# Two buffers for layer 1's projection weights, and aggregated q by way of GpSimd's DMA queue

**Profile.** How to read it: one execution, slowest core, us unless ns; L and a number is a source line. 1 busy time by engine, 2 the same in 40 slices (tenths; PEclk the granted TensorE clock), 3 DMA queues, 4 the chain that set the end, 5 groups by cost and what they waited for, 6 DMA issues and landing times.

```text
span 586.3 us, 7793 instructions; the slowest of 8 cores (577.2 to 586.3 us)
## 1 busy us (share of the span) xinstructions
PE 538.2 (92%) x3140; PEld 331.0 (56%) x3140; DVE 361.4 (62%) x498; ACT 213.0 (36%) x371; POOL 34.7 (6%) x39
## 2 busy tenths in 40 slices
PE   0899999999999999999999929972999999999996
PEld 0344566666666666876554416441656666465652
DVE  4442677667766776775322467982602389989766
ACT  0310555555555555755220511330133612311200
POOL 0457200100000003000000000000000000000000
PEclk9999999999999999999999959995999999999999
DMA  8694600100000000000004352677577562673005
GB/s 245 168 325 181 188 1 1 37 1 1 0 1 2 2 0 1 1 1 1 1 1 81 90 145 57 170 193 194 122 163 190 162 171 52 154 197 86 0 1 143
DMA packets 39251, 51.75 MB, mean 88 GB/s; under 512 B 18224, under 2 KB 33072, under 8 KB 38832
## 3 DMA queue, kind: packets, MB, share of 16 engines
q1 hardware_dynamic: 38064, 49.16, 31.8%
q10 hardware_dynamic: 1152, 2.10, 1.3%
HBM read 37.02 MB, written 14.22 MB: 87 GB/s over the span
## 4 chain that ended last, share of the span: by engine, by line
PE 82%; DMA 8%; SPq 4%; DVE 3%; issue 1%; ACT 1%; POOL 0%; DVEq 0%
PE bank L595 11%; PE bank L567 10%; PE bank L546 10%; PE scores L691 10%; PE bank L665 9%; PE bank L556 8%; PE scores L707 6%; PE bank L584 5%; PE bank L537 5%; SPq L494 3%; DMA w_sb<-in_w 3%; DMA image<-img 3%; PE bank L634 2%; PE bank L647 2%; DMA u<-in_x 1%; PE bank L653 1%
## 5 line engine op out<-in xcount | busy, mean ns | idle before, releaser
L595 PE MATMUL bank<-x,w_sb 128*128 128x512 f32 x192 | 90.8, 623 | 22.1 <-DMA w_sb<-in_w 21.6
L982 DVE TENSOR_REDUCE neg_max<-scores 128x1 f32<-128x1024 f32 x64 | 78.2, 1224 | 42.4 <-PE scores L691 40.8
L715 ACT ACTIVATE probs<-scores,neg_max 128x1024 f32<-128x1024 f32 x64 | 71.4, 1116 | 38.6 <-DVE neg_max L982 36.7
L691 PE MATMUL scores<-k_st,q_st 128*128 128x512 f32 x256 | 80.1, 435 | 0.6 <-ACT probs L715 0.6
L595 PEld LDWEIGHTS bank<-x,w_sb 128*128 128x128 f32 x192 | 37.2, 200 | 65.0 <-issue 64.5
L1042 DVE SCALAR_TENSOR_TENSOR acc<-pad,dw_kv_sb,acc 128x1024 f32<-128x1024 f32 x48 | 61.3, 1277 | 18.6 <-ACT acc L715 18.6
L556 PE MATMUL bank<-ident,probs 128*128 128x128 f32 x512 | 66.3, 272 | 0.5 <-DVE k_st L967 0.5
L556 PEld LDWEIGHTS bank<-ident,probs 128*128 128x128 f32 x512 | 59.3, 141 | 7.6 <-DVE k_st L967 0.7
L546 PE MATMUL bank<-u,wqk_sb 128*128 128x512 f32 x128 | 59.3, 612 | 3.3 <-ACT u L715 3.3
L567 PE MATMUL bank<-pt,vy 128*64 128x256 f32 x512 | 58.8, 382 | 0.6 <-DVE pt L987 0.6
L665 PE MATMUL bank<-feat,wproj_sb 128*128 128x512 f32 x128 | 58.5, 593 | 0.0
(11 more groups left out here) (80 smaller groups left out, 474.2 us busy)
## 6 DMA issues: line engine op xcount, KB each, us to landing
im<-image SPq DMA_DIRECT2D x96, 161.0 KB, 5.1
image<-img SPq DMA_DIRECT2D x8, 648.0 KB, 4.5
fused<-made_w SPq DMA_DIRECT2D x8, 576.0 KB, 3.6
wc<-fused SPq DMA_DIRECT2D x24, 192.0 KB, 4.4
w_sb<-in_w SPq DMA_DIRECT2D x4, 768.0 KB, 8.2
u<-in_x SPq DMA_DIRECT2D x4, 512.0 KB, 6.2
wqk_sb<-in_w0qk SPq DMA_DIRECT2D x4, 512.0 KB, 9.2
x<-in_x SPq DMA_DIRECT2D x1, 2048.0 KB, 10.9
```

The costliest lines, as they stand in the source:

```text
L595: last = mm(b[:], w1_sb[:, k, t, :], x1[:, k, h * HALF:(h + 1) * HALF], start=(k == 0), stop=(k == CB - 1))
L691: last = mm(scores[hd][:, h * HALF:(h + 1) * HALF], q_st[:, j % 2, hd, qb * P:(qb + 1) * P], k_st[:, j % 2, hd, part, h * HALF:(h + 1) * H ...
L715: return nc.scalar.activation(dst, src, func, **kw)
L982: v.tensor_reduce(neg_max[:, n % 4:n % 4 + 1], scores[n % 2][:], AX_X, ALU.max, negate=True)\
```

**Old kernel.**

| what | value |
|---|---|
| median of 3 runs | 587.61 us |
| profiled execution | 588.11 us, span 586.3 us (slowest core; the others from 577.2) |
| PE (TensorE) busy | 538.2 us, 92% |
| DVE (VectorE) busy | 361.4 us, 62% |
| ACT (ScalarE) busy | 213.0 us, 36% |
| POOL (GpSimd) busy | 34.7 us, 6% |
| P1 matmuls (L595) | 90.8 us busy, 22.1 us idle before, 21.6 of it for the DMA that fills w_sb |
| granted clock of PE, 340 to 360 / 360 to 380 us | 0.67 / 1.00 |
| granted clock of PE, 400 to 420 / 420 to 440 us | 0.72 / 1.00 |
| DMA of one set of weights, issue to landing | median 8.2 us |
| DMA of mixed / of q_agg, issue to landing | median 6.0 / 4.0 us |

**Reference program.**

```python
# layer 0
u = (x - mean) * rsqrt(var + 1e-5) * gn_weight + gn_bias
q, k, v = split(qkv_w @ u + qkv_b)                   # 8 heads, 64 channels each
x = x + out_w @ (softmax(q^T k * CH**-0.5) v) + out_b
# layer 1
qkv = w_qkv @ x                                      # 1536 x 512, the weights "w1"
agg = conv1x1(conv5x5_depthwise(qkv, w_dw), w_pw, groups=192)
q, k, v = heads of 8 channels of concat(qkv, agg)    # 64 heads of qkv, 64 of agg
q, k = relu(q), relu(k); v = [v, 1]
out = (v k^T) q ; out = out[:-1] / (out[-1:] + 1e-15)
return x + w_proj @ out
```

**Patch.**

`w1_sb` gets a second buffer and `w1_in` a second semaphore. The weights of sets 0 and 1 are loaded at the start; the load of set j + 2 is issued after the last product of set j, into that set's buffer. `vb_rows` moves to the memory that is freed after layer 0. The two transfers of a step QB, out to `mixed` and back to `q_agg`, with the wait between them, leave the sync engine's program and stand at the end of GpSimd's, in a loop of their own.

```diff
@@ tiles @@
-        w1_sb = sb("w1_sb", [P, CB, 3, P])
+        w1_sb = sb("w1_sb", [P, 2, CB, 3, P])
...
-        vb_rows = sb("vb_rows", [P, C])
...
+            vb_rows = sb0("vb_rows", [P, C])
@@ semaphores @@
-        w1_in, wproj_in, out_sent = sem("w1_in"), sem("wproj_in"), sem("out_sent")
+        w1_in = [sem(f"w1_in{i}") for i in range(2)]
+        wproj_in, out_sent = sem("wproj_in"), sem("out_sent")
@@ sync @@
-            sp.dma_start(w1_sb[:], w1[0]).then_inc(w1_in, 16)
+            for j in range(2):
+                sp.dma_start(w1_sb[:, j], w1[j]).then_inc(w1_in[j], 16)
...
-                if step[0] == "P1" and step[2:] == (2, 1) and step[1] + 1 < SETS:
+                if step[0] == "P1" and step[2:] == (2, 1) and step[1] + 2 < SETS:
                     sp.wait_ge(product, products(step))
-                    sp.dma_start(w1_sb[:], w1[step[1] + 1]).then_inc(w1_in, 16)
+                    sp.dma_start(w1_sb[:, step[1] % 2], w1[step[1] + 2]).then_inc(w1_in[step[1] % 2], 16)
...
-                elif step[0] == "QB":
-                    j = step[1]
-                    sp.wait_ge(pc_read, QIMAGES[j] + 1)
-                    sp.dma_start(mixed[j].rearrange("q p b -> p q b"),
-                                 mix[QIMAGES[j] % 2].rearrange("p (q b) -> p q b", b=BLOCKS)).then_inc(mixed_out, 16)
-                    sp.wait_ge(mixed_out, 16 * (j + 1))
-                    sp.dma_start(q_agg[j], mixed[j].rearrange("q p b -> (q p b)").rearrange("(p t) -> p t", p=P))\
-                        .then_inc(q_agg_in[j], 16)
@@ tensor @@
-                        pe.wait_ge(w1_in, 16 * (j + 1))
+                        pe.wait_ge(w1_in[j % 2], 16 * (j // 2 + 1))
...
-                        last = mm(b[:], w1_sb[:, k, t, :], x1[:, k, h * HALF:(h + 1) * HALF],
+                        last = mm(b[:], w1_sb[:, j % 2, k, t, :], x1[:, k, h * HALF:(h + 1) * HALF],
@@ gpsimd, at its end @@
+            for step in STEPS:
+                if step[0] == "QB":
+                    j = step[1]
+                    pool.wait_ge(pc_read, QIMAGES[j] + 1)
+                    pool.dma_start(mixed[j].rearrange("q p b -> p q b"),
+                                 mix[QIMAGES[j] % 2].rearrange("p (q b) -> p q b", b=BLOCKS)).then_inc(mixed_out, 16)
+                    pool.wait_ge(mixed_out, 16 * (j + 1))
+                    pool.dma_start(q_agg[j], mixed[j].rearrange("q p b -> (q p b)").rearrange("(p t) -> p t", p=P))\
+                        .then_inc(q_agg_in[j], 16)
```

**Effect.** The kernel now needs 3.6% less time.

The ratio to the kernel before is 0.9644 (95% interval 0.9582 to 0.9707), so about 567 us against 587.8; the profiled execution took 568.14 us, with a span of 566.0 us.

The account below looks back on a forecast made before the run. TensorE was taken as the bound, stopping twice for the next set's weights; removing the stops (21.6 us) and the clock lost behind them (5.1) gave 587.6 - 26.7 = 560.9, predicted as 561 us, range 556 to 567.

Parts of the forecast that it names:

- the weight buffers: TensorE between 337 and 419 us: a second buffer removes both weight stops, 21.6 us, and 5.1 us of lost clock, 26.7 together.
- the move of aggregated q: Sync engine's queue: the wait for its store leaves; it held the next image's store by about 1 us; given 0.
- The clock behind the stops: TensorE's first eight matmuls after each stop: 6.26 and 6.09 us instead of 3.60; removing this gives 2.66 + 2.49 = 5.1 us.
- VectorE in between: VectorE's reads of TensorE's banks: about 3.5 us late at the first, losing 2 to 3 us; 26.6 us earlier at the second.
- mostly recovered: At VectorE's second read it would be ready at about 387.5 us against 414.10, so most of the 2 to 3 us returns.
- the images that pass through DRAM depend on TensorE and move ahead with it: Image stores and reads through DRAM: they follow TensorE's earlier times; no loss was put in the sum.

**Why the forecast was right, and what its size left out.**

The forecast was 561 us, in a range of 556 to 567, with the weight buffers giving 26.7 us and the move of aggregated q nothing. The kernel came out 3.6% faster, about 567 us: the direction and the main cause were right, and some 6 us of the gain are missing. Below, PC(n) is TensorE's convolution of image n, which reaches it by twelve reads from DRAM.

**The cause.** The kernel is faster because TensorE no longer stops twice for the next set's weights. Those stops took 18.6 to 21.6 us per core before, 21.6 on the slowest, and are zero after. The forecast counted only these two between 337 and 419 us, and that reading was wrong by one: on the same core TensorE also stopped 2.12 us for image 1 in PC(1), at 382 us, which is gone after the change, too. With the buffers alone, on the two cores whose clock was never cut, layer 1 took 236.1 us from its first full product to the end, against 257.1 to 265.1 before; with the queue moved alone it took 258.3 to 263.5.

**The clock behind the stops** was forecast at 5.1 us and is there: the eight matmuls took 6.26 and 6.09 us after a stop and take 3.60 now; the granted clock at 340 to 360 and 400 to 420 us was 0.67 and 0.72. On core 5 it is now 1.00 at 340 to 360 us, and 0.83 at 400 to 420, where the waits for image 3 stand. The Trainium skill ("TensorE: Matmul & The Clock Gate", "Part 1: The HAM clock gate") has TensorE fall from 2.4 to 1.2 GHz after idling; the trace agrees, with a granted clock of 0.50 at 346 to 352 us, at the end of the first stop and behind it, and 6.26 us where 3.60 is the time at full clock.

**VectorE in between.** That VectorE comes late to the first product of v and k (VK) was seen, and sized at 2 to 3 us; it is 1.52 + 0.32 = 1.84 us, on every core. But it was then said to be mostly recovered and left out of the sum, which was wrong: before, core 5 took 86.1 us from layer 1's first full product to PC(2); less its stops (18.64), the clock behind them (5.27 + 5.24 - 2 x 3.43 = 3.65; at full clock the next matmul starts 3.43 us after the first of eight) and one wait for an image (0.51) that is 63.3, and with the 1.84 added 65.1, and 65.1 was measured. On five of the eight cores the granted clock fell right behind these 1.8 us of idling (to 0.50 at 358 to 360 us on core 0), and PC(1) started another 1.7 us later (28.6 us after PC(0), against 26.9 on the other three).

**The step that failed** is that "the images that pass through DRAM depend on TensorE and move ahead with it". Image 3 did not move ahead far enough. From PC(2) to PC(4) a core took 39.3 us before, and up to 46.2 after, which is 6.8 more: on the slowest core PC(3) waited 2.12 + 2.08 us for image 3, and the low clock behind the waits cost another 2.3 (0.25 + 1.29 + 0.78 on the three groups of matmuls that follow). Two things meet there.

First, the slack that the stop itself had given is gone. In both kernels a load of 768 KB of weights goes out right in front of image 3's store, in the same queue, and the store is slow: it landed in 8.1 to 9.1 us on the eight cores before and in 9.4 to 10.5 after. Before, those were set 2's weights, TensorE stood still for them, and PC(2), which frees the buffer of the reads, began 14.3 to 15.5 us after the store's issue; the reads waited for PC(2) alone and started 1.61 us after its beginning on every core. Now they are set 3's, nothing waits for them, and PC(2) begins 2.5 to 5.8 us after the store's issue. The reads wait for the store, 3.0 to 5.6 us longer than for their buffer, and their lead over PC(3) shrank from 14.7 us to 9.1 to 11.6. Second, aggregated q (`mixed` in the diff) is stored from GpSimd's queue at the moment at which its data is ready, which is in the midst of these reads: the longest read took 7.3 to 10.9 us, against 5.3 to 7.4 with two buffers and aggregated q behind them. On the two cores on which it went out 0.2 and 0.3 us ahead of the first read the longest took 10.9 and 10.8 us, and on the six on which it went out 0.2 to 2.3 us behind it, 7.3 to 9.7.

With aggregated q put back on the sync engine PC(3) didn't wait on the two cores whose clock was never cut, one of which had a lead of only 9.05 us, where two cores of the full change with leads of 9.1 us waited 3.5 and 4.2. With the weights of set 3 issued behind the reads it didn't wait on two such cores, with leads of 14.3 and 14.7; on the first of them aggregated q's store went out 5 us behind the first read, and the longest took 6.7 us. The short lead without aggregated q's traffic rests on that one core, so the share of each of the two is not settled. Over all executions, the cores with a granted clock of 0.99 or more had mean spans of 558.9 us and 558.5 us in these two kernels (six cores each), against 562.2 in the full change (32 cores). That the other cores' transfers play a part isn't excluded, but beside cores slowed to 0.81 such cores of the full change still had 561.6. A timed ratio for either is not to be had from these runs.

So the move of aggregated q, which was given 0 us in the forecast, is worth nothing by itself (258 to 263 us of layer 1, as before), and beside the buffers it very likely has a share in the 6.8 us that image 3 costs the slowest core. The Trainium skill ("DMA: Bandwidth & Descriptors", "Issuing engines are not separate DMA queues") has transfers from all issuing engines run on the same 16 DMA engines and interleave. The traces fit that, though they don't show the interleaving itself: reads issued from the sync engine landed up to 10.8 us after their issue on core 5 while GpSimd's transfer ran, and within 6.5 us without it.

**The sum, for the slowest core** (core 0 before, core 5 after): 586.3 - 21.6 (stops) - 5.5 (clock behind them, 6.26 + 6.09 - 2 x 3.43) - 2.1 (a wait for image 1 that went away) + 1.8 (VectorE) + 6.8 (image 3) + 1.9 (layer 1 begins later on this core) - 1.3 (from PC(4) to the end, 132.96 against 131.69) = 566.3, against 566.0 measured. The terms are good to a few tenths each. The forecast took the stops from the core on which they were longest; the mean span of the eight cores fell by 19.5 us. The later beginning of layer 1, 1.1 us in the mean, lies within the 3.5 us by which the cores of one execution differ in it, and no run tells its cause.

**What to carry to other kernels.**

When a second buffer takes a stop away, everything behind the stop is pulled forward, but each queue only as far as its own chain of waits allows. So redo the sum for every transfer that had slack because of the stop (image 3's store took 8 to 9 us before as well, and the stop hid it), with what now stands in front of it in its queue and beside it on other queues. A prefetch needn't go out as soon as its buffer is free: the one here is issued 60 us ahead of its use and in front of a store that is needed in 20. And moving a transfer to an idle engine's queue also moves it in time: it goes out when its data is ready, here 8.5 us earlier (395.04 us against 403.56 on the same core with the queue put back), among the reads that were urgent.

**What the runs showed of the hardware.**

- Right behind 1.8 us of idling in two pieces the granted clock fell to 0.50 for a while on five of eight cores and not on three, though all eight idled alike: the price was 1.7 us or nothing.
- The granted clock was cut to 0.81 for 158 to 163 us (139 and 140 where the kernel's end came first) on two cores at a time (0 and 1, 2 and 3, 4 and 5, 6 and 7) while the others had 1.00. With the buffers alone, cores 4 and 5 had spans of 557.0 and 560.1 us and cores 6 and 7 588.1 and 586.6.
- A store of 648 KB behind a load of 768 KB in one queue landed in 8.1 to 10.5 us in the kernels before and after, on all their cores, where the median store of the slowest core landed in 4.5 and 3.4 us. With that load moved behind it, it landed in 7.4 and 8.0 us on the two cores whose clock was never cut.
